# Third pass of a two-layer kernel: the affine values move into PSUM, and a tile becomes 4 channels by 4 units

## What was changed

All of it is in pass 3. A tile is now 4 channels by 4 units (two pairs d, two halves e), again 2 MiB of y, 1 MiB of h and 2 MiB of output. Loads: y and h of a tile are one contiguous piece for each partition, of 16 KiB and 8 KiB; three slots each. The h load of tile t+3 waits for the affine part of tile t, the y load for its x1. Stores: the output slot holds two tiles (8 channels), three such slots go round, and four stores of 1 MiB, in pieces of 2 KiB, go out after every second tile.

DVE's affine operations have 512 elements, two for each of 4 channels, and write into PSUM. ACT rectifies 1024 elements at a time from PSUM, and TensorE adds diag(1 - a) * relu to what DVE wrote there (two matmuls of 512 columns a channel; the products with the identity are gone). x1 is written straight into the output slot, in 16 operations of 256 elements: 13 on ACT, 3 on DVE (`HELPED`). `finish` then reads PSUM and adds into the output slot, 1024 elements a channel. The loop body holds 12 tiles in place of 4. Eight matmuls ahead of the pass open the banks.

```diff
-            def load_3(i, c):
-                sp.dma_start(y3_slot(s).rearrange("p e c f -> p c e f"), row(y_half[...]) ...
-                sp.dma_start(h3_slot(s).rearrange("p (c f) -> p c f", c=8), row(h_half[...]) ...
+            def load_y3(i, c):
+                sp.dma_start(y3_slot(c % 3).rearrange("p c d e n f -> p (c d e n f)"),
+                             row(y_four[:, c % 4], 3 * i + c // 4)).then_inc(y3_loaded[c % 3], 16)
+            def load_h3(i, c):
+                sp.dma_start(h3_slot(c % 3), row(h_four[:, c % 4], 3 * i + c // 4)).then_inc(h3_loaded[c % 3], 16)
...
+                t = LAPS * i + c
+                if until_lap(i, c, T3 - 3):
+                    sp.wait_ge(affine_done, 4 * t + 4)
+                    load_h3(i, c + 3)
+                    sp.wait_ge(x1_rebuilt, PARTS * (t + 1))
+                    load_y3(i, c + 3)
+                if c % 2 == 0 and from_lap(i, c, 2):
+                    sp.wait_ge(added, 4 * t)
                     store_out(i, c - 1)
...
+            def relu(i, c, m):
+                act.wait_ge(affine_done, 4 * t + m + 1)
+                if m > 1 or from_lap(i, c, 1):
+                    act.wait_ge(combined, 4 * t + m - 1)
+                act.activation(relu_slot(m), h_acc[m], ACT.Relu, bias=minus_b2[:, ch:ch + 1],
+                               scale=-1.0).then_inc(relu_done, 1)
+            def rebuild_x1(i, c, part):
+                act.activation(out_slot(c // 2 % 3)[...], y3_slot(c % 3)[:, :, u // 2, u % 2, n], ACT.Identity, ...
+            def pass3(i, c):                       # ScalarE
+                for m in range(4):
+                    for part in range(max(4 * m, HELPED), 4 * m + 4):
+                        rebuild_x1(i, c, part)
+                    relu(i, c, m)
...
+            def affine(i, c, m):
+                if from_lap(i, c, 1):
+                    dve.wait_ge(added, 4 * (LAPS * i + c) + m - 3)
+                for e in range(2):
+                    last = dve.scalar_tensor_tensor(out=h_acc[m][:, BANK * e:BANK * (e + 1)]..., in0=parts[:, m, e], ...
+            def finish(i, c, m):
+                if m == 0:
+                    dve.wait_ge(x1_rebuilt, PARTS * (t + 1))
+                    dve.wait_ge(x1_helped, HELPED * (t + 1))
+                dve.wait_ge(combined, 4 * t + m + 1)
+                dve.scalar_tensor_tensor(out=values, in0=h_acc[m].rearrange("p (r f) -> p r f", f=S),
+                                         scalar=bn2_q[:, ch, 1:2], in1=values, ...
+            def pass3(i, c):                       # VectorE
+                if c % 4 == 0:
+                    copy_gn(i, c)
+                for m in range(4):
+                    affine(i, c, m)
+                    if m == 3:
+                        finish(i, c, 0)
+                    elif from_lap(i, c, 1):
+                        finish(i, c - 1, m + 1)
+                    if m < HELPED:
+                        help_x1(i, c, m)
...
             def pass3(i, c):                       # TensorE
-                pe.wait_ge(x1_rebuilt, t + 1)
-                    pe.matmul(sum_bank(m), ident[:, :], y3_slot(s)[:, :, m, :], start=True, stop=False)
-                    pe.matmul(sum_bank(m), diag[...], relu_slot(m), start=False, stop=True).then_inc(combined, 1)
+                for m in range(4):
+                    pe.wait_ge(relu_done, 4 * t + m + 1)
+                    for e in range(2):
+                        last = pe.matmul(h_acc[m][:, BANK * e:BANK * (e + 1)], diag[:, 4 * (c % 4) + m, :],
+                                         relu_slot(m)[:, BANK * e:BANK * (e + 1)], start=False, stop=True, ...)
+                    last.then_inc(combined, 1)
```

More of the change, by code:

```diff
@@ L302, in until, with laps, from_lap, until_lap @@
             return not (isinstance(i, int) and SLOTS * i + c >= n)
+        def laps(eng, body, total):
+            loops = (total - 8 - LAPS) // LAPS
+            for c in range(LAPS):
+                body(0, c)
+            with eng.Fori(0, loops) as i:
+                for c in range(LAPS, 2 * LAPS):
+                    body(i, c)
+            for c in range(LAPS, LAPS + 8):
+                body(loops, c)
+        def from_lap(i, c, n):
+            return not (isinstance(i, int) and LAPS * i + c < n)
+        def until_lap(i, c, n):
+            return not (isinstance(i, int) and LAPS * i + c >= n)
         def row(ap, b):
@@ L652, in _ @@
             unpack(last, SLOTS - 1)
[L654 to L675, removed]
+            def relu(i, c, m):
+                t, ch = LAPS * i + c, 4 * (c % 4) + m
+                act.wait_ge(affine_done, 4 * t + m + 1)
[3 more added lines that the diff above has]
+                               scale=-1.0).then_inc(relu_done, 1)
@@ new lines, in rebuild_x1 @@
+            def rebuild_x1(i, c, part):
+                u, n, half, g = part // NQ, part % NQ, c % 2, c // 4 % 3
+                act.activation(out_slot(c // 2 % 3)[:, u % 2, u // 2, n, 4 * S * half:4 * S * (half + 1)].rearrange(
+                                   "p (c f) -> p c f", f=S),
+                               y3_slot(c % 3)[:, :, u // 2, u % 2, n], ACT.Identity, bias=gnb[:, g, u, 0, n:n + 1],
+                               scale=gnb[:, g, u, 1, n:n + 1]).then_inc(x1_rebuilt, 1)
@@ L685, in _ @@
+            laps(act, pass3, T3)
         @block.vector
@@ L978, in affine @@
                                                     op0=ALU.mult, op1=ALU.add)
[L979 to L995 removed]
+                last.then_inc(affine_done, 1)
@@ new lines, in help_x1 @@
+            def help_x1(i, c, part):
+                half, g, pair, u, n = c % 2, c // 4 % 3, c // 2, part // NQ, part % NQ
+                if part == 0:
+                    dve.wait_ge(gn_copied, 3 * i + c // 4 + 1)
+                    if c % 2 == 0 and from_lap(i, c, 6):
+                        dve.wait_ge(out_stored[pair % 3], 64 * (2 * i + pair // 3))
+                dve.tensor_scalar(out_slot(pair % 3)[:, u % 2, u // 2, n, 4 * S * half:4 * S * (half + 1)].rearrange(
+                                      "p (c f) -> p c f", f=S),
+                                  y3_slot(c % 3)[:, :, u // 2, u % 2, n], gnb[:, g, u, 1, n:n + 1],
+                                  gnb[:, g, u, 0, n:n + 1], ALU.mult, ALU.add).then_inc(x1_helped, 1)
@@ L996, in finish @@
                                          op0=ALU.add, op1=ALU.add).then_inc(added, 1)
+            dve.wait_ge(banks_opened, 1)
             def pass3(i, c):
-                copy_gn(i, c)
-                for m in range(8):
+                if c % 4 == 0:
+                    copy_gn(i, c)
+                for m in range(4):
                     affine(i, c, m)
[L1003 to L1006, removed]
@@ L1007, in pass3 @@
-                if from_round(i, c, 1):
-                    finish(i, c - 1, 3)
-            rounds(dve, pass3, T3)
-            last = (T3 - SLOTS) // SLOTS
-            for m in range(4, 8):
-                finish(last, SLOTS - 2, m)
-            for m in range(8):
-                finish(last, SLOTS - 1, m)
+                    if m == 3:
[4 more added lines that the diff above has]
+                        help_x1(i, c, m)
@@ L1017, in _ @@
+            laps(dve, pass3, T3)
+            for m in range(1, 4):
+                finish((T3 - 8) // LAPS - 1, LAPS + 7, m)
         @block.tensor
```

139 lines of the change are left out of this document (65 added, 74 removed).

## What the kernel has to compute

```python
x = x + clifford_linear(_gn(x), w0) + b0           # layer 0
res = u = _gn(x)                                   # layer 1
h = sign(batchnorm(u, bn1))                        # statistics over the whole batch
h = grouped_conv3x3(h, sign(conv_w) * scale)       # 16 groups
h = batchnorm(h, bn2) + res                        # statistics over the whole batch
x = x + where(h > 0, h, prelu_a * h)
```

## Where the time went without the edit

| what | value |
|---|---|
| times of the three runs | 4488.47, 4488.86, 4490.48 us |
| span of the profiled execution | 4487.7 us, 1.2 us under the median |
| pass 3, from the first affine operation to the end | 2765.2 to 4487.7 us |
| busy share of the span: PE, DVE, ACT | 95%, 93%, 85% |
| busy from 3000 to 4400 us: PE, DVE, ACT | 1384, 1320, 1123 of 1400 us |
| bytes moved in all | 1612 MB |

### Profiler output for the unedited kernel

One profiled execution on the slowest core, in us unless ns is written; L12 is line 12 of the kernel. 1 busy time (PEld: TensorE's weight loads), 2 busy tenths in 40 slices (PEclk: granted clock), 3 DMA queues, 4 the chain that ended last, 5 costly groups with the idle time before them and its releaser, 6 DMA issues.

```text
span 4487.7 us, 81369 instructions
## 1 busy us (share of the span) xinstructions
PE 4269.4 (95%) x21700; PEld 2707.2 (60%) x21956; DVE 4158.1 (93%) x9974; ACT 3795.5 (85%) x5265; POOL 1469.1 (33%) x3476
## 2 busy tenths in 40 slices
PE   6999999999999997999999996999999999999999
PEld 5999999999999996444444443444444444444443
DVE  5999999999999998999999998999999999999998
ACT  7999999999999996777777775888787878788786
POOL 3888888888888886000000000000000000000000
PEclk9999999999999998999999998999999999999999
DMA  5999999999999998999999998999999999999998
GB/s 186 320 318 320 316 319 317 320 317 320 316 319 317 320 316 303 407 408 408 408 408 408 408 408 319 391 396 395 395 395 395 395 395 394 394 395 394 396 394 322
DMA packets 946134, 1612.16 MB, mean 359 GB/s; under 512 B 27762, under 2 KB 421746, under 8 KB 946098
## 3 DMA queue, kind: packets, MB, share of 16 engines
q1 hardware_dynamic: 946098, 1611.74, 99.2%
HBM read 940.55 MB, written 671.09 MB: 359 GB/s over the span
## 4 chain that ended last, share of the span: by engine, by line
DMA 30%; PE 27%; DVE 17%; SPq 12%; issue 8%; ACT 6%; DVEq 0%; POOL 0%; ACTq 0%
DMA out<-ring_x 16%; DMA h_scratch<-ring_x 15%; PE psV L1045 14%; PE psT L1028 8%; SPq L417 7%; DVE ring_x L976 5%; DVE early L768 4%; DVE ring_x L994 3%; ACT ring_x L628 3%; PE psV L1042 3%; SPq L401 2%; DVE ring_z L759 2%; ACT ring_g L573 2%; SPq L363 2%; DVE ring_x L989 1%
## 5 line engine op out<-in xcount | busy, mean ns | idle before, releaser
L1045 PE MATMUL psV<-W0T,ring_gT 128*128 128x128 f32 x8192 | 1080.4, 275 | 47.9 <-issue 33.2
L1045 PEld LDWEIGHTS psV<-W0T,ring_gT 128*128 128x128 f32 x8192 | 1077.1, 192 | 33.7
L768 DVE BATCH_NORM_STATS2 early<-ring_z 128x6 f32<-128x128 f32 x4096 | 822.7, 274 | 0.0
L759 DVE SCALAR_TENSOR_TENSOR ring_z<-psV,x_r,ring_x 128x1024 f32<-128x1024 f32 x512 | 657.3, 1284 | 118.0 <-DVE early L768 76.7
L663 ACT ACTIVATE late<-ring_x,minus_b 128x512 f32<-128x512 f32 x1024 | 639.5, 707 | 0.0
L852 DVE BATCH_NORM_STATS2 h_tup<-ring_x 128x6 f32<-128x512 uint16 x1024 | 630.9, 678 | 0.5
L472 POOL TENSOR_SCALAR ring_y<-ring_z,u_r,u_nm 128x1024 f32<-128x1024 f32 x508 | 601.0, 1199 | 35.6 <-POOL gn L491 35.6
L579 ACT ACTIVATE ring_g<-ring_x,x_ms 128x1024 f32<-128x1024 f32 x512 | 585.2, 1143 | 0.0
L566 ACT ACTIVATE ring_gT<-psT 128x1024 f32<-128x1024 f32 x512 | 523.7, 1023 | 49.9 <-PE psT L1028 24.1
L1028 PE MATMUL psT<-ident,ring_x 128*128 128x128 f32 x4096 | 539.4, 275 | 4.0 <-ACT rank_lhs L585 0.4
L628 ACT ACTIVATE ring_x<-ring_x,bn_c 128x2048 f16<-128x2048 f32 x256 | 533.4, 2084 | 5.3 <-DVE bn_c L834 5.3
(11 more groups left out here) (161 smaller groups left out, 5559.9 us busy)
## 6 DMA issues: line engine op xcount, KB each, us to landing
ring_x<-in_x SPq DMA_DIRECT2D x128, 2048.0 KB, 8.7
y_scratch<-ring_y SPq DMA_DIRECT2D x128, 2048.0 KB, 13.2
ring_x<-y_scratch SPq DMA_DIRECT2D x512, 512.0 KB, 9.2
out<-ring_x SPq DMA_DIRECT2D x256, 1024.0 KB, 11.6
h_scratch<-ring_x SPq DMA_DIRECT2D x256, 512.0 KB, 10.8
ring_y<-y_scratch SPq DMA_DIRECT2D x64, 2048.0 KB, 10.9
ring_z<-y_scratch SPq DMA_DIRECT2D x64, 2048.0 KB, 11.0
ring_g<-h_scratch SPq DMA_DIRECT2D x64, 1024.0 KB, 13.0
```

The costliest lines, as they stand in the source:

```text
L759: dve.scalar_tensor_tensor(out=ring_z[:, c % 2, cols], in0=psV[:, j % 2, :], scalar=x_r[:, s, j:j + 1], in1=ring_x[:, s, cols], op0=ALU.mu ...
L768: last = dve.bn_stats(z_tup[:, s, j, 2 * r:2 * r + 2, :].rearrange("p h t -> p (h t)"), ring_z[:, c % 2, SL * j + 2 * S * r:SL * j + 2 * S ...
L1045: last = pe.matmul(psV[:, j % 2, P * r:P * (r + 1)], ring_gT[:, j, P * r:P * (r + 1)], W0T[:, :], start=False, stop=(r % 4 == 3))
```

## Measured

Change in run time: -1.4%.

The changed kernel takes 4426.3 us (median of four runs, 4420.8 to 4435.9), the kernel before in the same runs 4489.1: a ratio of 0.9862 (95% interval 0.9849 to 0.9876), 62.8 us faster. Forecast were 4411, with a range of 4350 to 4468. The profiled execution is the slowest of the four, 4435.9 us with a span of 4434.1, so rows of its steady part are some 0.2% long.

What follows compares the result with a forecast made beforehand. Pass 3 was taken as bound by the DMA queue, TensorE a near second. From 4487.7 us, 54 for longer pieces and 23 for less idle queue were taken off: 4410.6 on the span, 4411 to 4412 as median, range 4350 to 4468.

Steps and rivals of the forecast that it cites:

- The bound: Pass 3 goes at the pace of the DMA queue, 13.27 us a tile at 395 GB/s, with TensorE close at 12.9.
- The size of the pieces: Longer y and h loads in pass 3 raise the queue from 395 to 408 GB/s, 54 us less.
- Rival C: Piece size is not the cause, mixed reads and writes are; pass 3 stays at 395 GB/s, 4465 us; 15%.
- The idle queue: Empty DMA queue at pass 3's head and end falls from 35 to 12 us, 23 us less.
- opening matmuls: At the head of pass 3 they end about 1 us later than DVE could begin, counted in the 23.
- The ring of 12.0 us: Chain of DVE and ACT operations waiting on each other in pass 3, 12.0 us a tile, under the queue's 12.85.
- The rebuild of 256 elements: ScalarE's operation making one part of x1 in pass 3, put at 0.51 us, bounds 0.40 and 0.72.
- rivals D and E: D: ring at 12.9 to 13.3 us, 4420 to 4470, 8%; E: ACT's rebuild costing nearly 512's, about 4625, 5%.
- Rival F: PE idles between channels in pass 3 and its clock stays low, 13.7 us a tile, 4523 us; 5%.

Runs made afterwards that it cites:

- Experiment 4: Changed kernel with the h loads from tile 3 on cut to 16 words a partition: 4347.0 us, ratio 0.9685.
- experiment 1: Kernel before with only pass 3's loads changed, y in one piece of 16 KiB and h in one of 8 KiB a partition: 4476.1 us, ratio 0.9972.
- experiments 2 and 3: Changed kernel with loads in old pieces, y 2 KiB and h 1 KiB: 4504.3 us; then h alone in 1 KiB pieces, y in 16 KiB: 4457.8 us.
- experiment 11: Changed kernel with the loop written out and loads in the old pieces of 2 and 1 KiB: 4489.5 us, ratio 0.9998.
- experiment 8: Changed kernel with the loop over laps of 12 tiles written out in full, no jumps: 4406.7 us, ratio 0.9801.
- experiment 12: Changed kernel with the loop written out and output stored in pieces of 4 KiB instead of 2, to other places: 4363.0 us, ratio 0.9715.
- experiment 9: Changed kernel with the loop written out and the h loads from tile 3 on cut to 16 words a partition: 4309.6 us.
- Experiment 5: Changed kernel with HELPED = 2, so VectorE rebuilds two of the 16 parts of x1 and ScalarE 14: 4424.3 us, ratio 0.9858.
- Experiments 7 and 10: Changed kernel with stores spread, two after each tile instead of four after every second: 4420.1 us; with pass 3 stores issued by GpSimd instead of SyncE: 4418.2 us.
- experiment 6: Changed kernel with the product diag(1 - a) * relu for e = 0 only, 4 products a tile instead of 8: 4418.1 us, ratio 0.9840.

## Looking back

### Why the prediction came out 15 us low

- **The bound.** Right: a full queue before and after. Experiment 4 shows that taking bytes away speeds it up, experiment 1 that the old engine work stood so close behind (TensorE at 12.9 us a tile) that long pieces alone give 13 us of their 83.
- **The size of the pieces, forecast at 54 us.** Right in kind and too small. Rival C is refuted by experiments 2 and 3. The full effect, experiment 11 against 8, is 83 us. I held all the traffic at 408 GB/s, because from 2 to 4 KiB little was gained in the earlier trace rows; long loads go at 431, and stores gain from 2 to 4 KiB too (experiment 12). The 382 that I read for stores alone are from the last 4 us of the program; in the midst of the pass they go at 409.
- **The idle queue, forecast at 23 us.** It was 15: at the head 15 us are idle and not 10, at the end 5 and not 2. The first affine operation came 3.5 us later than before: 2.3 of them because pass 2 ended later in this execution (the last constant at 2764.5, before and in experiment 8 at 2762.2), and some 1.1 for the opening matmuls, as forecast.
- **The ring of 12.0 us.** Right: 11.91 in experiment 9, and 12.1 inside the loop. The rebuild of 256 elements was put at 0.51 us and took 0.49 to 0.52, so rivals D and E had no ground. That the ring can hide under the queue is right on the average alone: every other tile goes at the ring's pace, and the queue is caught up with in the next. Experiment 5 left the ring as it was and does not test this.
- **The missing term.** Nothing in the sum priced the loop. It costs 20 us (experiment 8), and without it the kernel stands at 4406.7, 4 under the forecast. That a body of 12 tiles costs more than one of 4 is shown for the stops, which the kernel before does not have; no run has the body of 4 in the changed kernel or the kernel before written out, so how much of the 20 us comes from the body's length is open.
- **Something that I did not find.** With the old pieces and no loop the kernel is level with the one before (experiment 11), though its idle ends are 20 us shorter (15 in all, by a share of 0.73 from 2772 to 2808 and 0.41 from 4470 to 4476): its rate is 390 GB/s where the kernel before has 395, which is 671.1 x (1/0.390 - 1/0.395) = 22 us. What takes it is open. Experiments 7 and 10 moved the stores, but with long loads only, and neither gave anything clear. Also open is why the changed kernel runs at 403, and at 411 written out, and not at the 422 that 431 for its loads and 409 for its stores would give. Its rate also falls over the pass, from 415 GB/s (3000 to 3300) to 396 (3900 to 4200), while written out it falls from 414 to 409 and in experiment 5 from 406 to 405; I have no shown cause.
- **Rival F.** The clock does fall at times, and the mean is 0.94. It had fallen after 2.58 us of idleness at 3319.2, and it had not after 3.84 us at 3529.5 (1.98 us for four records). It is no price that can be measured as long as the queue is the bound (experiment 6).
- **Luck.** Forecast were 54 and 23 us, 77 in all. By the experiments the pieces give 83, everything else without the loop nothing (experiment 11), and the loop takes 20. So the pieces were 29 us too low, the rest 23 too high, and a term of 20 was missing: three errors that nearly cancel. The mechanism was right, and that the number came within 15 us is partly luck.

In parts: the pieces of the loads give 83 us, the loop takes back 20, everything else (VectorE into PSUM, half the products, three slots, stores by pairs) is level by itself, but without it the pieces give 13.

### What to carry to other kernels

A full queue has a price for each piece: before moving work between engines, look at the packet counts and ask for the longest contiguous run that the layout allows, on the store side too; the best version with the reference's output is experiment 8, and experiment 12 shows 44 us more for a layout that could store 4 KiB at a time. When two resources stand within a few per cent of each other, the gain comes only with both edits, and each alone looks useless. A loop body grown threefold is a change of its own: look for instruction transfers that come back with every lap, and write the loop out once to see what it costs. Idle time that seems to wait for nothing is no proof of it: with a lap's period it was the loop, with the period of the stores it was a wait for y.

### What the runs showed of the hardware that I had not expected

- Loads in pieces of 8 and 16 KiB went at 431 GB/s for 12 us, 2 KiB stores at 409, and a pass with pieces of 16, 8 and 4 KiB at 425 (423 to 426 in each 300 us from 3000 to 4200).
- A restart of the loop of 12 tiles left ScalarE idle for 3.9 to 4.2 us, with an instruction transfer 1.8 us before it went on; the 4-tile loop of the kernel before shows no such wait and no instruction transfer from 3000 to 4400 us. In the body of the loop a tile took 12.08 us, written out 11.91.
- With 4 products of 0.86 us (at full clock) a tile, TensorE's clock stayed at 1.2 of 2.4 GHz over the whole pass (0.50), busy 774 of 1200 us; with 8 it was mostly at 2.4 (mean 0.94). After 2.58 us idle two channels took 5.40 us (at 3319.2), after 3.84 us idle one took 1.98, as at full clock (at 3529.5).
- SyncE was held for 20.6 us while it issued four stores of 1 MiB into a full queue (at 3303.9).
